# Graph network on one core: half of the second layer's h1 transposes moved from TensorE to VectorE

### What is the reference?

```python
h = relu(layernorm(x))
x = x + (((1 + eps) * h + segment_sum(h[src], dst)) @ W + b)           # first layer
h = relu(layernorm(x))
msg = relu(concat([h[dst], h[src], edge_attr, u0]) @ W1.T + b1)        # one row for each edge
agg = segment_sum(msg, dst)
x = x + relu(concat([h, agg, u0]) @ W2.T + b2)                         # second layer
```

### Which lines change?

Four h1 chunks of a turn are turned by VectorE.

VectorE turns chunks 0 to 3 in sixteen instructions a turn, each on 32 partitions and four blocks of 32x32, from `YD` straight into the first half of `H1T`. TensorE keeps chunks 4 to 7 and writes them to the first half of `ps[0]`; the fifth message tile goes to the second half. The ScalarE copy of the first half is gone. The load of `YD` now waits for VectorE's transposes as well, and TensorE waits for them before it multiplies `H1T`. The four dst tiles are fetched as before.

```diff
@@ -38,6 +38,7 @@
 T_GROUPS = HALF_CHUNKS
 HALF_WINDOW = 320
 MAIN, REST = 256, 64
+BLOCK = 32
 NODE_RANGE = [(h * HALF + lo, h * HALF + hi) for h in range(2) for lo, hi in ((0, MARKS[2]), (MARKS[1], HALF))]
 LATE = HALF - MARKS[3]
 OH_AT = [sum(hi - lo for lo, hi in NODE_RANGE[:c]) for c in range(TILES)]
@@ -336,7 +337,6 @@
             oht_ready = sem("oht_ready")
             oh2_ready = sem("oh2_ready")
             src_made = sem("src_made")
-            sel_half = sem("sel_half")
             sel_made = sem("sel_made")
             src_kept = sem("src_kept")
             h1t_half = sem("h1t_half")
@@ -403,6 +403,7 @@
                 def load_h1(t):
                     if t >= Y_SLOTS:
                         sp.wait_ge(sel_made, t - Y_SLOTS + 1)
+                        sp.wait_ge(h1t_half, t - Y_SLOTS + 1)
                     sp.wait_ge(h1_stored[t % S_SLOTS], stored_of(t))
                     sp.dma_start(YD[:, t % Y_SLOTS, :, :], h1_chunk[t]).then_inc(yd_in[t % Y_SLOTS], 16)
 
@@ -576,6 +577,17 @@
                                                        ALU.is_equal)
                     last.then_inc(oh2_ready, 1)
 
+                def turn_h1(t):
+                    dve.wait_ge(yd_in[t % Y_SLOTS], 16 * (t // Y_SLOTS + 1))
+                    if t >= 2:
+                        dve.wait_ge(z2_made, t - 1)
+                    h1 = YD[:, t % Y_SLOTS, 0:HALF_CHUNKS, :]
+                    h1t = H1T[:, t % 2, 0:HALF].rearrange("p (j n) -> p j n", j=HALF_CHUNKS)
+                    for f in range(0, P, BLOCK):
+                        for n in range(0, P, BLOCK):
+                            last = nc.vector.transpose(h1t[f:f + BLOCK, :, n:n + BLOCK], h1[n:n + BLOCK, :, f:f + BLOCK])
+                    last.then_inc(h1t_half, 1)
+
                 def finish(t):
                     dve.wait_ge(z2_kept, t + 1)
                     dve.wait_ge(xr_in[t % 2], 16 * (t // 2 + 1))
@@ -587,6 +599,8 @@
                         onehot_2(i)
                     if i + 2 < NB:
                         onehot_t(i + 2)
+                    if 0 <= i < NB:
+                        turn_h1(i)
                     if 0 <= i - 1:
                         finish(i - 1)
 
@@ -655,18 +669,16 @@
                                              bias=c1_col).then_inc(msg_kept, 1)
                     t = i + 1
                     if t < NB:
-                        act.wait_ge(sel_half, t + 1)
-                        nc.scalar.copy(H1T[:, t % 2, 0:512], ps[0][:, 0:512]).then_inc(h1t_half, 1)
                         act.wait_ge(src_made, t + 1)
                         nc.scalar.copy(SRCT[:, :], pw[:, bank6 - 128:bank6 + 512]).then_inc(src_kept, 1)
                     if 0 <= i < NB:
                         act.wait_ge(m2_made, i + 1)
                         nc.scalar.copy(M2[:, 0:512], pw[:, bank7:bank7 + 512])
-                        nc.scalar.copy(M2[:, 512:640], ps[0][:, 0:P]).then_inc(m2_kept, 1)
+                        nc.scalar.copy(M2[:, 512:640], ps[0][:, 512:640]).then_inc(m2_kept, 1)
                     if t < NB:
                         act.wait_ge(sel_made, t + 1)
                         nc.scalar.copy(SELT[:, :], pw[:, bank4:bank4 + 640]).then_inc(sel_kept, 1)
-                        nc.scalar.copy(H1T[:, t % 2, 512:1024], ps[0][:, 512:1024]).then_inc(h1t_kept, 1)
+                        nc.scalar.copy(H1T[:, t % 2, 512:1024], ps[0][:, 0:512]).then_inc(h1t_kept, 1)
 
             def fast_tensor(pe):
                 for i in range(NB + 1):
@@ -714,13 +726,14 @@
                 pe.wait_ge(rt_right, NB)
                 pe.wait_ge(x1t_ready, NB)
                 pe.wait_ge(h1_ready, NB)
-                turned, z = ps[0], ps[1]
+                turned, spare, z = ps[0][:, 0:512], ps[0][:, 512:1024], ps[1]
                 sel, tail, srcs, msg = pw[:, 0:512], pw[:, 512:1024], pw[:, 1024:1536], pw[:, 1536:2048]
 
                 def select(t, j):
-                    h1 = YD[:, t % Y_SLOTS, j, :]
-                    last = nc.tensor.matmul(turned[:, j * P:(j + 1) * P], h1, ident, is_transpose=True, start=True,
-                                            stop=True, skip_group_check=True)
+                    h1, last = YD[:, t % Y_SLOTS, j, :], None
+                    if j >= HALF_CHUNKS:
+                        last = nc.tensor.matmul(turned[:, (j - 4) * P:(j - 3) * P], h1, ident, is_transpose=True,
+                                                start=True, stop=True, skip_group_check=True)
                     if j % 2 == 1:
                         c = j // 2
                         if c == 0:
@@ -737,6 +750,7 @@
                 for i in range(-1, NB + 1):
                     t = i - 1
                     if t >= 0:
+                        pe.wait_ge(h1t_half, t + 1)
                         pe.wait_ge(h1t_kept, t + 1)
                         if t >= 1:
                             pe.wait_ge(z2_kept, t)
@@ -779,7 +793,6 @@
                             pe.wait_ge(m2_kept, t - 1)
                         for j in range(4):
                             last = select(t, j)
-                        last.then_inc(sel_half, 1)
                         pe.wait_ge(yg_in[t % E_SLOTS], 16 * TILES * (t // E_SLOTS + 1))
                         if t >= 1:
                             pe.wait_ge(rest_kept, t)
@@ -791,9 +804,7 @@
                     if 0 <= i < NB:
                         pe.wait_ge(msg_kept, i + 1)
                         for c in range(TILES):
-                            if c == 4 and t < NB:
-                                pe.wait_ge(h1t_half, t + 1)
-                            to = msg[:, c * P:(c + 1) * P] if c < 4 else turned[:, 0:P]
+                            to = msg[:, c * P:(c + 1) * P] if c < 4 else spare[:, 0:P]
                             last = nc.tensor.matmul(to, MSGT[:, c * P:(c + 1) * P], w2[1], start=True, stop=True,
                                                     skip_group_check=True)
                         last.then_inc(m2_made, 1)
```

### Where does the old version spend its time?

One profiled execution on the slowest core, in us unless ns is written; L12 is line 12 of the kernel. 1 busy time (PEld: TensorE's weight loads), 2 busy tenths in 40 slices (PEclk: granted clock), 3 DMA queues, 4 the chain that ended last, 5 costly groups with the idle time before them and its releaser, 6 DMA issues.

```text
span 1031.0 us, 16823 instructions
## 1 busy us (share of the span) xinstructions
PE 938.3 (91%) x4861; PEld 655.3 (64%) x4861; DVE 549.5 (53%) x1653; ACT 635.5 (62%) x1377; POOL 699.7 (68%) x743
## 2 busy tenths in 40 slices
PE   0599999999999999659999999999999999999997
PEld 0466666666666666436766766666666666666674
DVE  3799999999999999312222232232222322222322
ACT  0499999999999999714444444444444444444443
POOL 2777666666666667467777777777777777777710
PEclk9999999999999999959999999999999999999999
DMA  4569888888888887576877677777777776786762
GB/s 116 131 196 253 242 253 235 241 239 251 233 245 233 251 248 223 188 195 151 248 230 211 200 218 233 236 209 206 228 241 207 208 211 214 225 231 212 213 198 103
DMA packets 259740, 221.80 MB, mean 215 GB/s; under 512 B 66220, under 2 KB 229488, under 8 KB 259648
## 3 DMA queue, kind: packets, MB, share of 16 engines
q1 hardware_dynamic: 236464, 175.10, 57.9%
q0 software_dynamic: 22144, 45.40, 15.6%
q10 hardware_dynamic: 1040, 0.22, 0.1%
HBM read 143.56 MB, written 77.07 MB: 214 GB/s over the span
## 4 chain that ended last, share of the span: by engine, by line
PE 39%; POOL 35%; issue 12%; ACT 6%; DMA 4%; DVE 1%; POOLq 0%; ACTq 0%
POOL YG L457 20%; POOL YS L449 14%; PE ps L696 11%; PE ps L709 9%; ACT X1T L638 5%; PE pw L688 5%; PE ps L704 4%; DMA YG<-h_scratch,pair_windows 4%; PE ps L700 2%; PE ps L750 2%; PE pw L772 2%; PE ps L745 1%; POOL XG L440 1%; PE pw L788 1%; ACT H L613 1%
## 5 line engine op out<-in xcount | busy, mean ns | idle before, releaser
L440 POOL DMA_INDIRECT XG<-in_x_dram,pair_windows x245 | 244.3, 997 | 126.1 <-issue 73.4
L457 POOL DMA_INDIRECT YG<-h_scratch,pair_windows x245 | 247.4, 1010 | 87.5 <-issue 72.6
L449 POOL DMA_INDIRECT YS<-h_scratch,pair_windows x196 | 191.3, 976 | 62.2 <-issue 59.3
L582 DVE TENSOR_TENSOR XR<-ZR,XR 128x1024 f32<-128x1024 f32 x49 | 60.1, 1227 | 281.4 <-DMA XR<-x1t_scratch 248.7
L601 ACT ACTIVATE H<-XD,NMR,RX 128x128 f32<-128x128 f32 x392 | 163.9, 521 | 3.1 <-DVE NMR L508 3.1
L648 ACT ACTIVATE ZR<-ps,c_cols 128x1024 f32<-128x1024 f32 x49 | 54.5, 1113 | 166.6 <-PE ps L755 166.6
L613 ACT ACTIVATE H<-pw,NMR,RX 128x128 f32<-128x128 f32 x392 | 141.7, 473 | 1.1 <-DVE NMR L508 1.1
L696 PE MATMUL ps<-OH,HE 128*128 128x368 f32 (+1 forms) x392 | 126.0, 465 | 0.0
L750 PE MATMUL ps<-OH,M 128*128 128x368 f32 (+1 forms) x392 | 124.0, 459 | 0.0
L750 PEld LDWEIGHTS ps<-OH,M 128*128 128x128 f32 x392 | 74.5, 190 | 55.9 <-issue 23.4
L564 DVE TENSOR_SCALAR OHT<-DB,consts_sb 128x64 f32<-128x64 f32 x98 | 21.9, 272 | 155.7 <-DMA DB<-in_dst_dram 150.0
(11 more groups left out here) (94 smaller groups left out, 1571.8 us busy)
## 6 DMA issues: line engine op xcount, KB each, us to landing
XD<-in_x_dram SPq DMA_DIRECT2D x49, 512.0 KB, 4.3
x1t_scratch<-X1T SPq DMA_DIRECT2D x49, 512.0 KB
h_scratch<-H SPq DMA_DIRECT2D x49, 512.0 KB
YD<-h_scratch SPq DMA_DIRECT2D x49, 512.0 KB, 6.0
XR<-x1t_scratch SPq DMA_DIRECT2D x49, 512.0 KB
out_dram<-XR SPq DMA_DIRECT2D x49, 512.0 KB, 7.0
EA<-in_eaT_dram SPq DMA_DIRECT2D x98, 160.0 KB
XG<-in_x_dram,pair_windows POOLq DMA_INDIRECT x245
```

The lines of the kernel that those rows point to most:

```text
L440: nc.gpsimd.indirect_dma_start(out=XG[:, t % G_SLOTS, c, :], out_offset=None, in_=x, in_offset=bass.IndirectOffsetOnAxis(ap=PW[:, t, c, 0: ...
L449: nc.gpsimd.indirect_dma_start(out=YS[:, t % D_SLOTS, c, :], out_offset=None, in_=h1_dram[0:min(t + 2, NB) * SUPER, :], in_offset=bass.Ind ...
L457: nc.gpsimd.indirect_dma_start(out=YG[:, t % E_SLOTS, c, :], out_offset=None, in_=h1_dram, in_offset=bass.IndirectOffsetOnAxis(ap=PW[:, t, ...
```

### How long did it take before?

| what | value |
|---|---|
| time, median of 3 runs | 1035.79 us (1034.94 to 1038.21) |
| profiled execution: time, span | 1033.14 us, 1031.0 us |
| busy share of the span | PE 91%, PEld 64%, DVE 53%, ACT 62%, POOL 68% |
| DVE in 40 slices, first layer / second | mostly 9 / mostly 2 (tenths) |
| POOL fetch `YG` (L457) / `YS` (L449) / first layer's `XG` (L440) | 1010 / 976 / 997 ns each |
| chain that ended last | PE 39%, POOL 35%, issue 12% |

### What was expected?

GpSimd's nine fetches a turn were taken to bound the second layer, TensorE only its last turns. A 1.7 us saving there, perhaps 1.8 us of GpSimd's waits too, and VectorE's work hidden, led to 1033.6 us, range 1030 to 1039.

### Faster or slower?

The edit hardly moved the run time (-0.3%).

| | before | after |
|---|---|---|
| time, median of 20 runs each | 1035.12 us | 1032.56 us |
| profiled execution: time, span | 1033.14, 1031.0 us | 1033.61, 1031.5 us |
| busy share PE / DVE / ACT / POOL | 91 / 53 / 62 / 68% | 89 / 76 / 59 / 68% |

The ratio is 0.997 with a 95% interval of 0.9957 to 0.9983: faster by 1.8 to 4.5 us, with the middle, 0.3%, on the very bound between "within 0.3%" and "faster by over 0.3%". The two profiled executions don't show the gain, since single executions spread by more (1028.67 to 1035.84 us after the change); from them only what happens inside a turn is read.

The account below looks back on a forecast made before the run.

Parts of the forecast that it names:

- within 0.3%: Outcome class for the whole kernel's time: a change of no more than 0.3% either way, given a chance of 0.52.
- faster by over 0.3%: Outcome class for the whole kernel's time: a gain of more than 0.3%, given a chance of 0.30.
- GpSimd sets the pace of the second layer until the tail: Second layer: nine row fetches cost GpSimd 11.2 to about 11.6 us a turn, TensorE 11.15; TensorE leads only in the last turns.
- Four transposes: TensorE, second layer: four fewer transposes save about 0.42 us a turn, paying only in about four last turns, 1.7 us.
- The 1.8 us that GpSimd was said to wait for TensorE: Second layer: GpSimd waited for TensorE in 6 cases, 1.8 us together, which may go as well.
- Sixteen transposes: VectorE, second layer: the added small transposes take 0.2 to 0.3 us each, 3 to 5 us a turn, hidden in idle time.
- The way to slower: Second layer: VectorE's transposes might hold up fetches by 0.3 us a turn over 44 turns, giving about 1047 us; slower had 0.18.
- The argument given against it: First layer: VectorE is over nine tenths busy with one-input work, yet a fetch still takes 0.997 us.

### Why was the prediction right?

The kernel went from 1035.12 to 1032.56 us, ratio 0.997 (0.9957 to 0.9983). Forecast were 1033.6 us, in a range of 1030 to 1039, with "within 0.3%" the likeliest; the time lies in the range, and the gain on the bound between that class and the next. That the middle came so close is in part luck: of its terms one was too large and one came to nothing, and half of the measured gain is not accounted for.

- **GpSimd sets the pace of the second layer until the tail: shown, and the main cause of the small gain.** In both kernels GpSimd issues fetch after fetch with 0.30 to 0.32 us between them, and up to the last four turns that hold transposes a turn took 11.65 us on average before and 11.71 after. With two of a turn's nine fetches left out, the kernel before took 1011.93 us and the kernel after 995.43 us: there the same change is worth 16.5 us, because TensorE is then the pace, at 11.15 us a turn before and 10.82 after. With all nine fetches what TensorE saves becomes waiting for rows: between 560 and 1000 us its weight loads waited 32.6 us for them after the change, 16.5 us before.
- **Four transposes were taken at 0.42 us of TensorE's turn, 1.7 us over four tail turns: the right mechanism, a little too large.** The stretch that held them got shorter by 0.44 us, but the turn by 0.33 (11.15 to 10.82), that is 1.3 us in the tail. The products that read the messages now start within 0.05 us of the end of ScalarE's copy, 0.48 us behind it before, and take 0.1 us longer. With seven fetches a turn this is so in every turn; that it is a wait on the copy is read from the times, and no run took the copy away.
- **The 1.8 us that GpSimd was said to wait for TensorE might have gone too: it did not, as it was no loss.** After the change it is again 6 waits and 1.8 us. Each of the six is 0.30 us, the gap that stands ahead of every fetch, so TensorE's release cost GpSimd no time that shows.
- **Sixteen transposes were estimated at 0.2 to 0.3 us each, 3 to 5 us a turn, hidden: they took 0.302 us on average, 5.04 us a turn, and were hidden.** VectorE's idle time ahead of the addition was 5.9 us in the turn read before the change and 1.7 in the one read after it. With one transpose a turn in place of sixteen the kernel took 1033.39 us, no faster.
- **The way to slower, that the transposes hold up the fetches, did not come about.** The 174 fetches that ran beside transposes alone took 0.940 to 0.954 us; one that started beside the two-input addition took 1.68 us. With an operation on one tensor in place of the addition the kernel took 1023.32 us, and the fetches beside the transposes stayed at 0.95. The argument given against it was weak, though: that a fetch took 0.997 us beside the one-input work of the first layer. That is above the undisturbed 0.944 us, and the one-input operation that replaced the addition stretched fetches as well, one to 1.29 us.

Open is the rest of the gain: the tail shows 1.3 us, the interval of the measurement begins at 1.8. By the means of all fetches and 0.944 us as the undisturbed one, the 441 fetches were stretched by 22.4 us together in the profiled execution before and by 24.6 after, which fits that TensorE took over 1.85 us later in the latter. If this sum is smaller on average after the change, that would be the rest; one profile of each kernel can't show it.

### What carries over to other kernels?

An engine that is 91% busy need not be the one that sets the pace: look at who waits for whom. Here GpSimd, at 68%, issued one fetch after another with only its own 0.30 us between them, which isn't counted as busy, and TensorE waited for GpSimd's rows. A wait that a view puts down to another engine costs nothing when it is no longer than the gap that is there anyway. To see what a saving on the second-slowest engine would be worth, take work away from the slowest one in both kernels and compare again: 2.6 us became 16.5 us when two of nine fetches were left out. Before more is taken from TensorE here, the fetches, or what stretches them, have to go: a shorter operation in place of the addition alone was worth 9 us.

### What did the runs show of the hardware?

A fetch by index issued from GpSimd took 0.94 us undisturbed. The two-input fp32 addition from SBUF to SBUF (1.23 us) held up the fetches that started while it ran: 42 of them in the kernel after, started between 0.1 and 1.1 us behind its start, ended 0.81 to 0.82 us behind its end, whatever was left of it, one at 1.68 us, the longest at 1.94. Fetches that had started ahead of it were not held up (12 of them, at most 0.952 us). A one-input fp32 operation of the same size (0.76 us) in its place held up those that started 0.17 to 0.48 us behind its start in the same way, until 0.81 to 0.82 us behind its end, and also those that had started 0.15 to 0.43 us ahead of it, which ended 0.12 us behind its end, as one of 1.29 us. So it did not let fetches pass, it held them for a shorter time. Beside fp32 transposes of 32 partitions by 128 columns alone, 174 fetches took at most 0.954 us. The Trainium skill, "SBUF — State Buffer", section "SBUF: two separate sides", says that VectorE holds the port pair it shares with GpSimd when it runs in a two-port mode or reads two SBUF tensors (the second case against GpSimd work that reads SBUF), and that in the first GpSimd can't write descriptors meanwhile; the stretched fetches, which read their row numbers from SBUF, agree with both cases. That the one-input replacement took only 0.781 us on average for 1,024 columns, against 1.226 us for the addition, fits the two-port mode that the Trainium skill, "VectorE: DVE Perf Modes", section "Mode 2×_2P — use both read ports for one tensor", describes for single-source fp32 work between SBUF tensors. The transposes, also from SBUF to SBUF, took 302 ns for 128 columns and held nothing up.
